# Reordering a software pipeline over four engines: second tokens a step later, transposes between two halves of a projection

## Chip, cores and metric

The kernel runs on one core of a Trainium2 chip. The metric is the device time of one execution in microseconds, as the median of several; lower is better. Two times of this kernel that differ by less than about 0.5% can't be told apart.

## What is computed

A small transformer layer over 16 sequences of 128 tokens, model width 192: embedding with LayerNorm, causal attention of 6 heads on low-rank projections with rotary embedding, and a feed-forward part of width 768 whose weights are first mixed from masks. All in fp32.

```python
h = tok_table[ids] + seg_table[seg] + pos_table          # (16, 128, 192)
h = layernorm(h) * gamma + beta
x = layernorm(h)                                          # "first tokens", x1
q, k, v = x @ qA @ qB, x @ kA @ kB, x @ vA @ vB           # 6 heads of 32
q, k = rope(q), rope(k)
p = softmax(causal(q @ k.T / sqrt(32)))
h = h + (p @ v) @ o_w
x = layernorm(h)                                          # "second tokens", x2
h = h + gelu(x @ W0.T + b0) @ W1.T + b1                   # W0, W1: weights times coefficient masks
```

## The kernel before

**Tiles.** One sequence (128 tokens on 128 partitions, 192 columns) is one "row" of the program; there are 16, `b` = 0 to 15. `H` holds all of them in SBUF. The feed-forward part works on groups of four sequences (512 columns), in six chunks of 128 hidden columns.

**Pipeline.** `pipeline(step, after)` runs `step(t)` and then `after(t)` for t from FIRST to LAST on every engine. A stage with offset d works at step t on row b = t - d, if that is one of the 16. The offsets stand at the top of the file: GATHER -5, EMBED -4, STAT0 and AGGR0 -3, NORM0 and STAT1 -2, AGGR1 and TOKENS -1, PROJ 0, SCORE 1, VALUES, OUT and NORM2 2, TOKENS2 3. So a sequence passes through some eight steps, and a step does a piece of work for each of several sequences. There is no planner: the order of the work on each engine is the order of the `if is_row(t, ...)` blocks of its `step`, written by hand, and engines work in order; a wait holds back everything behind it on the same engine. Semaphores count finished rows.

**A step of the loop, engine by engine, before the change.**

- TensorE (`block.tensor`): projection of row t into `qkv` in two halves (L861 on 128 rows, L865 on 64 rows); causal fill and scores of row t-1 (L879, L883); transposes of the reciprocal sums `rinv_wide` of row t-2 (L893); transposes of `x2` of row t-3 into `ps_ow` (L900); transposes of `H` of row t+1 into `ps_v` (L910, L911); values of row t-2 (L922); transposes of `qk` of row t (L932); output projection of row t-2, also into `ps_ow` (L948); transposes of the probabilities of row t-1, in place in the score banks (L959).
- DVE (`block.vector`): rotation of row t in two products (`cos_part` L610, `sin_part` L612); maximum of row t-1 (L622); the two differences that make the low parts of `x2T` (L632, L633, `x2_done`); statistics of the embedding; `oT` (L646); the two instructions of the first normalisation (L653, L656); aggregates (L664, L671); addition of the attention to `H` (L676, `h1_done`); reciprocal (L683); embedding (L696); second and first statistics (L702, L707); second aggregate (L714).
- ScalarE (`block.scalar`): value copy (L487), `rinvT` (L492), `x2T` (L497), `x1T` (L505), six exponentials (L468), `qkT` (L525), `pT` (L532), `x2` (L541).
- GpSimd (`block.gpsimd`): addition that ends the rotation (L367), gather of row t+5 (L329), low parts of the weights (L350, L355), inverse deviations (`inv_std`, a sum L340 and a power L342) for AGGR1, AGGR0, the spread of the reciprocals (L392), and the inverse deviation and `nbias` (L402) of row t-2.

**Around the loop.** Steps 0 and 1 also make the coefficients of the weights; before step 2, TensorE waits for all of them (`coef_done` at t == VALUES - 1), and ScalarE copies them at the start of the next step behind a prefill of `H` (L451). Steps 12 to 16 multiply the weights (`mix_weights` on DVE), and split them into high and low parts (ScalarE, GpSimd). From step 16 on the first group's six hidden chunks (`hidden`, L843; GELU L477; `split_hidden` L739 and L741 on DVE) are put between the last steps' work. After the loop, `overlapped(g)` runs the chunks of group g+1 between the results of group g (L970, L972), beginning with `hidden(g + 1, 0, ...)`.

## Time and profile before

| What | Value |
| --- | --- |
| Time, median of 3 runs | 210.47 us (209.82 to 210.82) |
| The profiled execution's own time | 210.03 us |
| Its span, first to last instruction | 208.2 us |
| TensorE matmuls busy | 188.5 us (91%) |
| TensorE weight loads busy | 135.3 us (65%) |
| DVE busy | 142.2 us (68%) |
| ScalarE busy | 116.4 us (56%) |
| GpSimd busy | 104.4 us (50%) |
| Mean granted clock of TensorE | 0.966 |
| Chain that ended last, by engine | TensorE 44%, ScalarE 16%, GpSimd 15%, DVE 13%, issue 10% |

"Busy" counts the time in which an instruction was on the engine, also where it was stretched by something else. The chain that ended last is followed back from the last instruction to what released each one. A view of waits lists who stood idle and whose signal ended that. In a timeline, neighbouring instructions of one line are merged (x4), the first number is the start, the second the time from the first's start to the last's end; a start of the next group can lie before that end, since instructions are pipelined. Square brackets hold the idle time of the engine before the group and what ended it. PE is TensorE, ACT ScalarE, POOL GpSimd.

### The profile page before, as it was taken

To read this page: it belongs to the slowest core of one execution; us is meant where nothing else is said; L and a number is where in the kernel's file an instruction comes from. 1 tells how busy PE (TensorE), PEld (TensorE's weight loads), DVE (VectorE), ACT (ScalarE), POOL (GpSimd) and SP (SyncE) were. 2 spreads that over 40 slices of the span, in tenths; PEclk is the share of its full clock that TensorE was granted. 3 is DMA by queue.
4 is the path that set the end of the run, shared out by engine and by line. 5 is a ranking of instruction groups with operands and counts; after the bars stand their busy time and mean duration, and the time that the engine had idled before them with its cause. 6 is when DMAs were issued, how large, how long until landed. Compare 5 with 4: busy or idle time off the path is not lost.

```text
span 208.2 us, 4009 instructions
## 1 busy us (share of the span) xinstructions
PE 188.5 (91%) x1301; PEld 135.3 (65%) x1301; DVE 142.2 (68%) x384; ACT 116.4 (56%) x366; POOL 104.4 (50%) x187
## 2 busy tenths in 40 slices
PE   7988967999899999999999898869889999999874
PEld 5745634566566656665666566548568998989774
DVE  3777061578877977797778676854488688587762
ACT  2556255368766966786687579875862322232100
POOL 7668162557777787768743947764232104003300
PEclk9999597699999999999999999999999999999999
DMA  5275101011011101110100000000000002020021
GB/s 159 77 205 134 15 2 19 0 20 24 1 21 19 19 6 19 19 20 2 19 3 0 5 3 0 0 0 3 0 0 3 2 2 76 0 79 0 0 94 57
DMA packets 6502, 5.86 MB, mean 28 GB/s; under 512 B 841, under 2 KB 6105, under 8 KB 6482
## 3 DMA queue, kind: packets, MB, share of 16 engines
q1 hardware_dynamic: 4194, 3.65, 5.9%
q0 software_dynamic: 1920, 1.57, 5.1%
q10 hardware_dynamic: 368, 0.39, 0.7%
q8 instruction: 10, 0.16, 0.4%
q14 instruction: 10, 0.08, 0.1%
HBM read 4.03 MB, written 1.57 MB: 27 GB/s over the span
## 4 chain that ended last, share of the span: by engine, by line
PE 44%; ACT 16%; POOL 15%; DVE 13%; issue 10%; POOLq 0%; DVEq 0%; ACTq 0%
POOL rstd L342 8%; PE ps_qkv L843 7%; PE ps_s L970 6%; PE ps_x L843 4%; PE ps_s L792 4%; ACT x L541 4%; PE ps_qkv L861 3%; POOL ve L340 3%; PE ps_s L972 3%; ACT p L468 3%; DVE oT L646 2%; ACT v_sb L487 2%; PE ps_pv L970 2%; POOL nbias L402 2%; ACT x2T L497 2%
## 5 line engine op out<-in xcount | busy, mean ns | idle before, releaser
L468 ACT ACTIVATE p<-ps_s,nmax 128x128 f32<-128x128 f32 x96 | 33.9, 380 | 0.0
L342 POOL TENSOR_TENSOR rstd<-ve,half_neg 128x1 f32<-128x1 f32 x48 | 28.4, 592 | 3.9 <-POOL ve L340 0.2
L610 DVE SCALAR_TENSOR_TENSOR cos_part<-ps_qkv,rstd,rope_sb 128x384 f32<-128x384 f32 x16 | 9.9, 617 | 25.9 <-PE ps_qkv L865 25.9
L417 POOL TENSOR_TENSOR H<-H,b 128x768 f32<-128x768 f32 x4 | 8.0, 2010 | 37.0 <-PE ps_pv L972 37.0
L329 POOL DMA_INDIRECT H<-in_tok_table,ids_seg_sb x16 | 24.2, 1512 | 4.4 <-issue 2.8
L367 POOL TENSOR_TENSOR qk<-cos_part,sin_part 128x384 f32<-128x384 f32 x16 | 16.0, 999 | 20.3 <-DVE sin_part L612 20.3
L970 PE MATMUL ps_s<-w_parts,hT_hi 128*128 128x384 f32 x72 | 21.9, 357 | 2.2 <-DVE hT_lo L741 1.3
L861 PE MATMUL ps_qkv<-wqkv,x1T 128*128 128x288 f32 x64 | 20.6, 448 | 2.2 <-ACT coef_b L463 1.4
L541 ACT ACTIVATE x<-H,nbias,rstd 128x192 f32<-128x192 f32 x16 | 8.8, 547 | 23.8 <-POOL nbias L402 23.8
L741 DVE TENSOR_TENSOR hT_lo<-h_act,hT_hi 128x512 fp32r<-128x512 f32 x24 | 21.2, 882 | 0.8
L468 ACT ACTIVATION_READ_ACCUMULATOR p<-ps_s,nmax 128x1 f32 x96 | 21.0, 219 | 0.0
L340 POOL TENSOR_TENSOR ve<-mv,eps_sb 128x1 f32<-128x1 f32 x48 | 11.1, 231 | 19.8 <-DVE mv L671 14.1
L477 ACT ACTIVATE h_act<-ps_qkv,b 128x512 f32<-128x512 f32 x16 | 10.8, 689 | 16.0 <-PE ps_qkv L843 14.9
L972 PE MATMUL ps_s<-w_parts,hT_lo 128*128 128x192 f32 x72 | 18.1, 251 | 0.0
L948 PE MATMUL ps_ow<-wo_sb,oT 96*128 96x192 f32 x64 | 14.6, 350 | 3.8 <-DVE oT L646 3.8
L843 PE MATMUL ps_qkv<-x2T,w_hi 128*128 128x512 f32 x48 | 16.8, 404 | 0.0
L739 DVE CAST hT_hi<-h_act 128x512 fp32r<-128x512 f32 x24 | 10.1, 422 | 9.5 <-PE ps_pv L972 8.9
L959 PE MATMUL ps_s<-ident,p 128*128 128x128 f32 x96 | 15.1, 283 | 1.5 <-ACT p L468 1.3
L622 DVE TENSOR_REDUCE nmax<-ps_s 128x6 f32<-128x768 f32 x16 | 15.3, 958 | 1.6 <-PE ps_s L883 1.6
L970 PEld LDWEIGHTS ps_s<-w_parts,hT_hi 128*128 128x128 f32 x72 | 13.5, 188 | 3.3 <-DVE hT_lo L741 2.6
L861 PEld LDWEIGHTS ps_qkv<-wqkv,x1T 128*128 128x128 f32 x64 | 11.9, 207 | 4.9 <-ACT coef_b L463 1.6
L948 PEld LDWEIGHTS ps_ow<-wo_sb,oT 96*128 96x128 f32 x64 | 10.0, 189 | 7.6 <-DVE oT L646 7.5
(134 smaller groups left out, 446.4 us busy)
## 6 DMA issues: line engine op xcount, KB each, us to landing
out<-H SPq DMA_DIRECT2D x3, 384.0 KB, 2.6
w<-in_w_proj SPq DMA_DIRECT2D x1, 576.0 KB
rows_sb<-in_rows_in SPq DMA_DIRECT2D x2, 192.0 KB, 4.2
w<-in_w_fc SPq DMA_DIRECT2D x1, 384.0 KB
w<-in_w_fc SPq DMA_DIRECT2D x2, 192.0 KB
out<-H SPq DMA_DIRECT2D x4, 96.0 KB, 1.6
H<-in_tok_table,ids_seg_sb POOLq DMA_INDIRECT x16, 3.6
proj_sb<-in_qkv_low_rank ACTq DMA_DIRECT2D x2, 108.0 KB, 3.3
```

Of the source, the lines that this page charges most:

```text
L329: pool.indirect_dma_start(out=row(H, b), out_offset=None, in_=tok_table, in_offset=bass.IndirectOffsetOnAxis(ap=ids_sb[:, b:b + 1], axis=0 ...
L340: pool.tensor_tensor(ve[k][:, :], mv[k][b % 2][:, 1:2], eps_sb[:, :], ALU.add).then_inc(ve_done[k], 1)
L342: pool.tensor_tensor(rstd[k][b % 2][:, :], ve[k][:, :], half_neg[:, :], ALU.pow)\
L367: pool.tensor_tensor(qk[:, :].rearrange("p (n s e) -> p s n e", s=2, e=HD // 2), halves(cos_part), halves(sin_part), ALU.add).then_inc(qk_ ...
L468: e = act.activation(p[:, h * T:(h + 1) * T], s_bank[h // 2][:, (h % 2) * T:(h % 2 + 1) * T], ACT.Exp, bias=nmax[:, h:h + 1], accum_out=rs ...
L541: act.activation(x2[:, :], row(H, b), ACT.Identity, bias=nbias[b % 2][:, :], scale=rstd[2][b % 2][:, :])\
L741: dve.tensor_tensor(hT["lo"][:, w], x, hT["hi"][:, w].bitcast(fp32), ALU.subtract)\
L843: mm = pe.matmul(dst, lhsT(part, k, r), rhs(part, k, r), start=(i == 0), stop=(i == len(PARTS) - 1))
L861: pe.matmul(qkv[:, i * QKV:(i + 1) * QKV], x1T[:, 0:T], wqkv[:, i * QKV:(i + 1) * QKV], start=True, stop=False, skip_group_check=True)
L948: mm = pe.matmul(ps_ow[:, 0:D], oT[:, c * T:(c + 1) * T], wo_sb[:, c * D:(c + 1) * D], start=(c == 0), stop=(c == 1))
L970: pe.matmul(ps_y[r][:, 0:2 * D], hT["hi"][:, w], w1_parts[:, 2 * m * D:(2 * m + 2) * D], start=(m == 0), stop=(m == HC - 1), skip_group_ch ...
L972: mm = pe.matmul(ps_y[r][:, 0:D], hT["lo"][:, w], w1_parts[:, 2 * m * D:(2 * m + 1) * D], start=False, stop=(m == HC - 1), skip_group_chec ...
```

## The change

No arithmetic changes; the same instructions are issued, in other places. It does these things:

1. **Offsets.** AGGR0 goes from -3 to -2, so aggregate, inverse deviation and first normalisation of a row are in the same step (up to step 0 the old distance is kept by extra blocks on STAT0). NORM2 and TOKENS2 go from 2 and 3 to 3 and 4: the second tokens are made, transposed and copied one step later; the loop has one more step. The transposes of the probabilities and `pT` get an offset of their own, PROBS = 2: they are made in the step after the scores.
2. **TensorE's order:** first half of the projection, transposes of the probabilities (row t-2), second half, transposes of `x2` (row t-4), of `rinv_wide`, causal fill and scores, values, transposes of `H`, of `qk`, output projection. The `x2` transposes also wait for `h1_done` (the addition has read `ps_ow`). The output projection of row b waits for `x2_done` of b - 1 rows.
3. **ScalarE's order:** `qkT`, `pT`, `x2T`, `rinvT`, `x2`, values, high parts of the weights, `x1T`, exponentials.
4. **DVE's order:** rotation, maximum, `oT`, `x2T` differences, aggregates 0 and 1, statistics of the embedding, addition to `H`, first normalisation, embedding, reciprocal, statistics, second aggregate, products of the weights.
5. **GpSimd's order:** the inverse deviation of AGGR0 before that of AGGR1.
6. **Weights and first group.** The products of the weights are spread over steps 10 to 16. The chunks of the first group are put at other places of steps 16 to 19.

```diff
-AGGR0 = -3
+AGGR0 = -2
...
+PROBS = 2
 VALUES = 2
 OUT = 2
-NORM2 = 2
-TOKENS2 = 3
+NORM2 = 3
+TOKENS2 = 4
...
-SPLIT_STEPS = {12: range(0, 1), 13: range(1, 3), 14: range(3, 6), 15: range(6, 9), 16: range(9, NCOEF)}
+SPLIT_STEPS = {10: range(0, 1), 11: range(1, 2), 12: range(2, 3), 13: range(3, 5), 14: range(5, 7), 15: range(7, 9), 16: range(9, 11)}
...
-HID_PE = {"values": {DRAIN - 1: range(0, 1)}, "probs": {DRAIN - 1: range(1, 2)},
-          "behind": {DRAIN - 1: range(2, 3), DRAIN: range(3, HC)}}
-HID_ACT = {"inverse": {DRAIN: range(0, 3)}, "behind": {DRAIN: range(3, HC)}}
-HID_DVE = {DRAIN: range(0, HC - 2), DRAIN + 1: range(HC - 2, HC)}
+HID_PE = {"values": {DRAIN - 1: [0], DRAIN: [3]}, "probs": {DRAIN - 1: [1], DRAIN: [4]}, "turned": {DRAIN: [2]},
+          "behind": {DRAIN + 1: [5]}}
+HID_ACT = {"first": {DRAIN: [0]}, "inverse": {DRAIN: [1, 2], DRAIN + 1: [4]}, "behind": {DRAIN: [3], DRAIN + 2: [5]}}
+HID_DVE = {"first": {DRAIN: [0]}, "second": {DRAIN: [1]}, "behind": {DRAIN: [2], DRAIN + 1: [3], DRAIN + 2: [4, 5]}}
```

The places on GpSimd and TensorE, cut to what is moved:

```diff
+                if t > 1 and is_row(t, AGGR0):
+
+                    b = t - AGGR0
+                    inv_std(0, b)
                 if is_row(t, AGGR1):
...
-                if is_row(t, AGGR0):
-
-                    b = t - AGGR0
+                if t <= 0 and is_row(t, STAT0):
+
+                    b = t - STAT0
                     inv_std(0, b)
...
+                if is_row(t, PROBS):
+
+                    b = t - PROBS
+                    for h in range(HEADS):
+                        if h in (0, 4):
+                            pe.wait_ge(p_done, 2 * b + 1 + h // 4)
+                        mm = pe.transpose(s_bank[h // 2][:, (h % 2) * T:(h % 2 + 1) * T],
+                                          p[:, h * T:(h + 1) * T], ident[:, :])
+                    mm.then_inc(pT_ps, 1)
+                for m in HID_PE["turned"].get(t, ()):
+                    hidden(0, m, m)
+                if is_row(t, PROJ):
+
                     for i in range(2):
                         rows, k = slice(64 * i, 64 * (i + 1)), 2 - i
...
+                if is_row(t, TOKENS2):
+
+                    b = t - TOKENS2
+                    pe.wait_ge(x2_norm, b + 1)
+                    pe.wait_ge(h1_done, min(b + 2, B))
+                    if b == B - 1:
+                        pe.wait_ge(x2_done, b)
...
                     pe.wait_ge(oT_done, b + 1)
-                    if b >= 1:
-                        pe.wait_ge(x2_done, b)
+                    if b >= 2:
+                        pe.wait_ge(x2_done, b - 1)
+                    elif b == 1:
+                        pe.wait_ge(h1_done, 1)
                     else:
                         pe.wait_ge(wo_in, 16)
```

## Rows read from the trace of the kernel before

**Rows 1.** waits, 47 to 118 us: total us, times, longest

```profile
ACT x L541 <- POOL nbias L402: 16.9, 10, 1.9
```

**Rows 2.** timeline of TensorE, one step: start us, us, line, operation

```profile
84.88 0.92 PE L948 MATMUL ps_ow<-wo_sb,oT 96*128 96x192 f32 x4 [0.32 <-DVE oT L646]
85.63 0.91 PE L959 MATMUL ps_s<-ident,p 128*128 128x128 f32 x6
86.38 1.14 PE L861 MATMUL ps_qkv<-wqkv,x1T 128*128 128x288 f32 x4
87.44 0.76 PE L865 MATMUL ps_qkv<-wqkv,x1T 64*128 64x288 f32 x4
...
88.56 0.72 PE L883 MATMUL ps_s<-qkT 32*128 32x128 f32 x12
...
91.98 0.92 PE L948 MATMUL ps_ow<-wo_sb,oT 96*128 96x192 f32 x4 [0.31 <-DVE oT L646]
```

**Rows 3.** the same view of DVE: rotation of token 4, rotation of token 15

```profile
52.47 0.62 DVE L610 SCALAR_TENSOR_TENSOR cos_part<-ps_qkv,rstd,rope_sb 128x384 f32<-128x384 f32 x1 [1.07 <-PE ps_qkv L865]
...
131.95 0.62 DVE L610 SCALAR_TENSOR_TENSOR cos_part<-ps_qkv,rstd,rope_sb 128x384 f32<-128x384 f32 x1 [0.39 <-PE ps_qkv L865]
```

**Rows 4.** timeline of the drain: TensorE, DVE and GpSimd

```profile
135.47 0.92 PE L948 MATMUL ps_ow<-wo_sb,oT 96*128 96x192 f32 x4
...
148.36 0.92 PE L948 MATMUL ps_ow<-wo_sb,oT 96*128 96x192 f32 x4 [0.69 <-DVE oT L646]
...
150.10 0.18 DVE L714 BATCH_NORM_AGGREGATE mv<-bn 128x2 f32<-128x6 f32 x1
...
151.83 0.94 POOL L402 TENSOR_SCALAR nbias<-mv,rstd 128x1 f32<-128x1 f32 x1
...
154.07 0.47 PE L843 MATMUL ps_x<-x2T,w_hi 128*128 128x512 f32 x1 [0.23 <-ACT h_act L477]
```

**Rows 5.** timeline of TensorE where two small groups follow without a wait

```profile
125.42 0.42 PE L893 MATMUL ps_pv<-ident,rinv_wide 128*96 128x128 f32 x2
125.68 0.38 PE L900 MATMUL ps_ow<-ident,x 128*128 128x128 f32 x2
```

**Rows 6.** timeline of DVE in the step of rows 2

```profile
89.34 0.96 DVE L622 TENSOR_REDUCE nmax<-ps_s 128x6 f32<-128x768 f32 x1
...
90.48 0.29 DVE L632 TENSOR_TENSOR x2T<-ps_ow,x2T 128x128 fp32r<-128x128 f32 x1 [0.19 <-ACT x2T L497]
...
91.50 0.42 DVE L646 TENSOR_TENSOR oT<-ps_pv,rinvT 96x256 f32<-96x256 f32 x1
91.84 0.40 DVE L653 SCALAR_TENSOR_TENSOR H<-H,mv,rows_sb 128x192 f32<-128x192 f32 x1
...
93.30 0.38 DVE L696 SCALAR_TENSOR_TENSOR H<-seg_diff,seg_f,H 128x192 f32<-128x192 f32 x1
...
94.13 0.17 DVE L714 BATCH_NORM_AGGREGATE mv<-bn 128x2 f32<-128x6 f32 x1
```

**Rows 7.** timeline of GpSimd, step 0: addition before a gather, power behind

```profile
17.06 1.00 POOL L367 TENSOR_TENSOR qk<-cos_part,sin_part 128x384 f32<-128x384 f32 x1 [0.52 <-DVE sin_part L612]
...
20.16 0.57 POOL L342 TENSOR_TENSOR rstd<-ve,half_neg 128x1 f32<-128x1 f32 x1
```

**Rows 8.** timeline of GpSimd at the end of a step of the loop

```profile
94.90 0.18 POOL L340 TENSOR_TENSOR ve<-mv,eps_sb 128x1 f32<-128x1 f32 x1
...
95.81 0.26 POOL L402 TENSOR_SCALAR nbias<-mv,rstd 128x1 f32<-128x1 f32 x1
```

**Rows 9.** timeline of ScalarE in step 1, and TensorE's third projection

```profile
31.30 0.59 ACT L525 COPY qkT<-ps_x 96x512 f32<-96x512 f32 x1
...
32.66 0.83 ACT L451 COPY H<-pos_rope_sb 128x768 f32<-128x768 f32 x1
...
33.99 2.29 PE L861 MATMUL ps_qkv<-wqkv,x1T 128*128 128x288 f32 x4 [1.45 <-ACT coef_b L463]
```

**Rows 10.** the page's part 2: granted clock in 40 slices of 5.2 us

```profile
PEclk9999597699999999999999999999999999999999
```

More of the change, by code:

```diff
@@ L498, in step @@
                              ps_ow[:, 0:2 * T].rearrange("p (k n) -> p k n", k=2)).then_inc(x2_hi, 1)
+                if is_row(t, VALUES):
+                    b = t - VALUES
+                    act.wait_ge(rinvT_ps, b + 1)
+                    act.copy(rinvT[:, :], ps_pv[0:KH, 2 * T:4 * T]).then_inc(rinvT_done, 1)
+                for m in HID_ACT["inverse"].get(t, ()):
+                    gelu(0, m)
+                if is_row(t, NORM2):
+                    b = t - NORM2
+                    act.wait_ge(nbias_done, b + 1)
+                    if b >= 1:
+                        act.wait_ge(x2T_ps, b)
+                    act.activation(x2[:, :], row(H, b), ACT.Identity, bias=nbias[b % 2][:, :], scale=rstd[2][b % 2][:, :])\
+                       .then_inc(x2_norm, 1)
+                if is_row(t, PROJ):
+                    b = t - PROJ
+                    act.wait_ge(rope_parts, 2 * b + 2)
+                    act.activation(row(v_sb, b), qkv[:, 2 * D:3 * D], ACT.Copy, scale=rstd[1][b % 2][:, :]).then_inc(v_done, 1)
+                for n in SPLIT_STEPS.get(t - 1, ()):
+                    act.wait_ge(mixed, n + 1)
+                    if n < N0:
+                        w = chunk0(n // 2, n % 2)
+                        act.copy(w0_part["hi"][:, w], w0[:, w]).then_inc(w_hi, 1)
+                    elif n < N0 + HC:
+                        m = n - N0
+                        act.copy(w1_parts[:, 2 * m * D:(2 * m + 1) * D], w1[:, m * D:(m + 1) * D])\
+                           .then_inc(w_hi, 1)
                 if is_row(t, TOKENS):
@@ L634, in step @@
                                       ALU.subtract).then_inc(x2_done, 1)
[L635 to L658 removed]
+                for m in HID_DVE["second"].get(t, ()):
+                    split_hidden(0, m)
+                if t > 1 and is_row(t, AGGR0):
                     b = t - AGGR0
@@ L671, in step @@
                     dve.bn_aggr(mv[1][b % 2][:, :], bn[1][b % 2][:, :]).then_inc(stats[1], 1)
+                if is_row(t, STAT0):
+                    b = t - STAT0
+                    dve.wait_ge(emb_done, b + 1)
+                    dve.bn_stats(bn[0][b % 2][:, :], row(H, b)).then_inc(bn_done[0], 1)
                 if is_row(t, OUT):
@@ L697, in step @@
                            .then_inc(emb_done, 1)
+                if is_row(t, SCORE):
+                    b = t - SCORE
+                    dve.wait_ge(p_done, 2 * b + 2)
+                    if b >= 2:
+                        dve.wait_ge(rinv_spread, b - 1)
+                    dve.reciprocal(rinv[b % 2][:, :], rsum[b % 2][:, :]).then_inc(rinv_done, 1)
                 if is_row(t, OUT):
@@ L755, in between @@
                     mix_low_part()
-                for n in SPLIT_STEPS.get(t, ()):
-                    mix_weights(n)
-                for m in HID_DVE.get(t, ()):
+                for m in HID_DVE["behind"].get(t, ()):
                     split_hidden(0, m)
@@ L871, in step @@
                     keep_busy(WARM_COEF)
+                if is_row(t, TOKENS2):
[4 more added lines that the diff above has]
+                        pe.wait_ge(x2_done, b)
+                    for k in range(2):
+                        mm = pe.transpose(ps_ow[:, k * T:(k + 1) * T], x2[:, k * 64:k * 64 + 128], ident[:, :])
+                    mm.then_inc(x2T_ps, 1)
+                if is_row(t, VALUES):
+                    b = t - VALUES
+                    pe.wait_ge(rinv_spread, b + 1)
+                    if b >= 1:
+                        pe.wait_ge(oT_done, b)
+                    for c in range(2):
+                        mm = pe.transpose(ps_pv[0:KH, (2 + c) * T:(3 + c) * T], rinv_wide[:, c * KH:(c + 1) * KH], ident[:, :])
+                    mm.then_inc(rinvT_ps, 1)
                 if is_row(t, SCORE):
```

187 lines of the change are left out of this document (71 added, 116 removed).

## The prediction, made before the changed kernel ran

> **Forecast.** The kernel gets faster by about 4 us: some 206.7 us against 210.47 us, and the head, the token loop and the drain each give a part.
>
> **What bounds the kernel now.** I read the page's busy shares first and then its slices. TensorE is busy nine tenths of the time, but a busy TensorE still says nothing of what ends a step, so the next view was the table of waits in the middle of the token loop. There ScalarE waits in every step for `nbias` from GpSimd [rows 1]. The timeline of one step then shows a strict beat: the output projection (L948) starts at 84.88 and at 91.98, 7.10 us apart, and each time it waits for DVE's `oT` [rows 2]. The chain of waits, followed backwards through one step, goes round through all engines: DVE's aggregates, GpSimd's three inverse deviations and `nbias`, ScalarE's `x2`, value and 1/sum copies, the `x2T` copy, DVE's two `x2T` differences, then `oT`, the normalisation and again the aggregates. That ring of waits, not TensorE, is the 7.10 us. From the rotation of token 4 (52.47) to that of token 15 (131.95) the loop needs 79.48 us, 7.23 us a step: the last of them, which also prepare the weights, are slower than the beat [rows 3]. The head is a chain of single waits, the drain runs from the output projection of token 13 (135.47) to the first chunk of the second group (154.07) [rows 4], and the rest of the kernel, 54.1 us of the span, is a feed-forward part kept by TensorE, which the change does not touch.
>
> **Part 1, the ring is cut.** Second tokens (`x2`, its transposes, `x2T`) come one step later, so `nbias` is used only in the next step. ScalarE takes `qkT` and `pT` first, then `x2T`, 1/sum, and only then `x2` and the values. The old ring is gone. No instruction is added or removed in a step. What is late next is one of two new rings.
>
> *The DVE ring.* The output projection now waits for `x2_done` of token t-4, and DVE does those differences behind the maximum and `oT`. Behind this waiting instruction stands all of TensorE's next step; DVE's H addition, and with it the whole second half of DVE's order, waits for it too. Its length, from starts to starts [rows 2]: output projection 0.75, first half of the projection 1.06, the six transposes of the probabilities 0.70 (0.75 in the row, where the last two wait for the last exponential), second half and causal fill together 1.12, scores to the start of the maximum 0.78. Between them now stand the transposes of `x2` and of 1/sum: 0.26 each, by the one place where they run without a wait [rows 5], 0.52. On DVE [rows 6]: maximum 0.90 (0.96 long, the next instruction can start a little before its end), `oT` 0.34 from start to start, the two differences 0.30 each, and 0.06 to TensorE (91.50 plus 0.42 to 91.98). Sum 0.75 + 1.06 + 0.70 + 1.12 + 0.78 + 0.52 + 0.90 + 0.34 + 0.60 + 0.06 = 6.83 us. With every DVE duration at its full length, 0.15 for each small group on top of 0.25 (a wait satisfied late) and 0.15 for the handover it is 0.75 + 1.06 + 0.75 + 1.12 + 0.78 + 0.80 + 0.96 + 0.42 + 0.60 + 0.15 = 7.39 us.
>
> *The GpSimd ring.* AGGR0 moves from three steps ahead to two, so the aggregate, GpSimd's inverse deviation and the normalisation of one token now lie in the same step. Add and gather up to the next inverse deviation took 3.10 us with no wait in between (17.06 to 20.16), the power 0.57 [rows 7]. DVE then does two normalisations 0.40 each, less a little overlap, 0.78; embedding to the second statistics' aggregate 0.83, a reciprocal in between 0.10, the aggregate 0.17 [rows 6]. The handover to GpSimd I put at 0.15, then sum and power 0.91 (94.90 to 95.81) and `nbias` 0.26 [rows 8]; two more handovers 0.08. Sum 3.10 + 0.57 + 0.78 + 0.83 + 0.10 + 0.17 + 0.15 + 0.91 + 0.26 + 0.08 = 6.95 us. It holds while there are gathers, up to step 10; after that a shorter low part of the weights stands where the gather stood and the DVE ring decides. I take 6.95 us for the 11 steps, with 6.8 and 7.4 as the ends: 76.45 us, and 0.5 us for the first product of the weights, which now lies at the end of DVE's step 10 before the next rotation. Against 79.48 us that is **2.5 us less** (range 4.2 less to 2.4 more).
>
> ScalarE's copies of the weights now stand behind the value copy and beside TensorE's value products and transposes: nothing. If that cover were gone they would cost what they cost now, at most the 11 x 0.13 = 1.4 us by which the 79.48 us exceed eleven beats of 7.10. The other waits that move (`h1_done` before the `x2` transposes, `rinv_spread` from the step before) were satisfied 1 us and 0.2 us ahead by a schedule laid out from the same rows; the last is tight, but behind it lie only the fill, the scores and the DVE ring's second half, shorter than either ring.
>
> **Part 2, the head.** In step 1 ScalarE no longer copies `qkT` and `pT` between the last exponential and the prefill: 31.30 to 32.66, 1.36 us, and TensorE's third projection, which waits for `coef_b` behind them, can start at 32.63 instead of 33.99 [rows 9]. Part is given back: six transposes at the slow clock now lie inside that projection, ahead of the rotation, and from step 3 on the GpSimd ring counts from the third token's H addition, which gains only some 0.4 us. At the rotation of token 4 I expect **1.0 us less** (range 0 to 1.4). The rotation comes 0.1 us further before the output projection than now (that order is longer): plus 0.1 us.
>
> **Part 3, the drain.** From the output projection of token 13 to that of token 15 it is 12.9 us now [rows 4]. One chunk more lies before it, but ScalarE's late `pT` copies are partly covered by chunks: I take 12.8 (12.0 to 13.5). From there to DVE's last aggregate 1.74, from its start to the end of `nbias` 2.67, then `x2`, its transposes and the handovers 1.07 (152.77 to 154.07 without the last 0.23 of waiting): 18.3 us against 18.60, **0.3 us less** (1.2 less to 1 more). TensorE has finished chunk 5 by then, at about 16, and waits some 2 us: the chain from the last token is now bare.
> The 2.67 us hold a fact of their own: `nbias` took 0.94 there and 0.26 in the loop, while the first group's splits ran on DVE [rows 4, 8]. The Trainium skill (GPSIMD Engine Reference, Key points) says that GpSimd shares its SBUF interfaces with VectorE and contends with VectorE instructions that have two SBUF inputs or run in a 2-port mode. By that rule the split of chunk 2, which the change puts directly behind the last aggregate, slows the chain just as the old one did; without it `nbias` alone would be 0.7 us shorter and the time 206.0 us. The row agrees with the rule.
>
> **Sum.** 1.0 + 2.5 - 0.1 + 0.3 = 3.7 us off the profiled execution's own 210.03 us (span 208.2 and 1.8 around it): 206.3 us. That execution lies 0.4 us below the median of the three runs, 210.47 us, so the median comes to 206.7 us.
>
> **Rivals.**
> A. *The new rings are longer than I sum.* If the handovers cost part of what the long end says, a step is up to 7.2 us, as now: the loop gains nothing (11 x 0.25 = 2.75 us of the forecast are lost), head and drain remain: 209.4 us at most, 208.1 us halfway. For it: every number between two starts hides waits I can't see. Against: both rings come out below 7.0 from rows.
> B. *Slower: the wait for `x2_done` becomes the bound.* DVE's maximum, `oT` and differences, 1.9 to 2.1 us in one row before TensorE may go on, at the long end of every term and one more handover of 0.15: 7.54 us a step. Then 206.7 + 11 x 0.59 = 213.2 us. It decides from 7.39 us a step on. For it: TensorE already waits at this very place [rows 2], and `oT` and differences are in series. Against: it takes all ten terms at their upper end.
> C. *The clock.* In the loop's head TensorE stood for 1.45 us before 33.99, and that projection then took 2.29 us instead of 1.14, at the lower of its two levels, 1.2 GHz; the clock line shows 0.7 and 0.6 for the two slices of 5.2 us there, some 7 us at the lower level [rows 2, 9, 10]. The bare wait of 2 us at the end of the drain is of that kind. If the clock falls there, the first chunks of group 1 run at half speed: up to 3.5 us, 210.2 us, no change.
> D. *The change does little*, because each cut wait comes back one instruction later: the loop keeps its 79.48 us and the slow projection gives back the head's 1.0 us too: 206.7 + 2.5 + 1.0 = 210.2 us.
>
> **Chances.** Forecast (204.2 to 208.0 us) 0.58; A 0.17; B 0.08; C 0.09; D 0.05; faster than 204.2, should both rings be near 6.8 and the head keep all of its 1.36 us, 0.03. A measurement of this kernel can tell about 0.5% from no change, that is 209.4 and 211.5 us. Below lie the forecast, A and a part of C: 0.79; between, the most of C and D: 0.12; above, B and the rest: 0.09. The range that leaves 0.2 out goes from 204.2 to 209.8 us.
>
> **What would show it.** In the profile after: output projections 6.8 to 7.0 us apart in the loop, waiting for the DVE line of the differences and no longer for `oT`; `x2` on ScalarE without a wait of over 0.5 us; GpSimd's first sum after the gather without idle time; the third projection starting near 32.6; a wait of TensorE of 1 to 2 us before the last transposes of `x2`; granted clock 1.0 behind it. I am wrong if the beat is 7.1 us or more, if the score matmuls wait for `pT` (0.1 us of slack by my schedule), or if the clock falls in the drain.

## The result, and the profile after

The changed kernel takes 204.08 us (203.72 to 204.61, 4 runs) against 210.14 us of the one before (4 runs): a ratio of 0.9711, 95% interval 0.9673 to 0.975. It is 6.1 us faster, where 3.8 us were forecast, and lies 0.1 us below the range. The profiled execution took 203.72 us; its span is 201.9 us against 208.2.

The page: busy times, granted clock in 40 slices (now of 5.05 us), and the shares of the chain that ended last.

```profile
PE 181.5 (90%) x1301; PEld 137.9 (68%) x1301; DVE 139.7 (69%) x384; ACT 117.2 (58%) x366; POOL 105.6 (52%) x187
...
PEclk9999585899999999999999999999999999999999
...
PE 52%; POOL 21%; DVE 13%; issue 8%; ACT 4%; POOLq 0%; DVEq 0%
```

TensorE's share of the chain rose from 44% to 52%, ScalarE's fell from 16% to 4%: in most steps the chain no longer goes by the old ring's links on ScalarE (`x2`, values, 1/sum, `x2T`). The clock line still shows the two slow places in the head [rows 10].

Where the 6.3 us are is read from the same marks as before. First DVE, the rotations of tokens 2, 3, 4 and 15 [rows 3]:

```profile
37.42 0.62 DVE L647 SCALAR_TENSOR_TENSOR cos_part<-ps_qkv,rstd,rope_sb 128x384 f32<-128x384 f32 x1 [5.50 <-PE ps_qkv L896]
...
44.16 0.58 DVE L647 SCALAR_TENSOR_TENSOR cos_part<-ps_qkv,rstd,rope_sb 128x384 f32<-128x384 f32 x1
...
50.99 0.58 DVE L647 SCALAR_TENSOR_TENSOR cos_part<-ps_qkv,rstd,rope_sb 128x384 f32<-128x384 f32 x1
...
126.50 0.62 DVE L647 SCALAR_TENSOR_TENSOR cos_part<-ps_qkv,rstd,rope_sb 128x384 f32<-128x384 f32 x1 [0.21 <-PE ps_qkv L896]
```

The two of them that have no row yet of before:

```profile
37.59 0.62 DVE L610 SCALAR_TENSOR_TENSOR cos_part<-ps_qkv,rstd,rope_sb 128x384 f32<-128x384 f32 x1 [5.36 <-PE ps_qkv L865]
...
45.39 0.62 DVE L610 SCALAR_TENSOR_TENSOR cos_part<-ps_qkv,rstd,rope_sb 128x384 f32<-128x384 f32 x1 [1.07 <-PE ps_qkv L865]
```

Then TensorE: output projections of tokens 11, 12 and 15, and the last transposes of `x2`, 0.21 us ahead of the first chunk of the second group [rows 2, 4]:

```profile
116.49 0.89 PE L984 MATMUL ps_ow<-wo_sb,oT 96*128 96x192 f32 x4 [0.48 <-DVE x2T L677]
...
123.25 0.89 PE L984 MATMUL ps_ow<-wo_sb,oT 96*128 96x192 f32 x4 [0.39 <-DVE x2T L677]
...
142.63 0.81 PE L984 MATMUL ps_ow<-wo_sb,oT 96*128 96x192 f32 x4
...
147.54 0.44 PE L911 MATMUL ps_ow<-ident,x 128*128 128x128 f32 x2 [1.53 <-ACT x L523]
```

| Stretch | before | after | measured | forecast |
| --- | --- | --- | --- | --- |
| start to rotation of token 4 | 52.47 | 50.99 | -1.48 | -1.0 |
| to rotation of token 15, 11 steps | 79.48 | 75.51 | -3.97 | -2.5 |
| to output projection of token 13 | 3.52 | 3.50 | -0.02 | +0.1 |
| to first chunk of group 1 | 18.60 | 17.75 | -0.85 | -0.3 |
| to the end of the span | 54.1 | 54.1 | 0 | 0 |

The beat in steps 4 to 10 is 6.89 us (rotations at 50.99 and 92.35, six steps), in steps 11 to 15 it is 6.76 us (116.49 to 123.25) and less. The output projections of tokens 10 to 13 wait 0.38 to 0.58 us for L677, the second `x2T` difference, as the DVE ring has it. Those before start as shortly behind it (0.15 us), but TensorE has no idle time in front of them, and what went round in steps 4 to 10 is another chain. Followed back through one step of the changed kernel (start us, us, engine, tile, line):

```profile
74.18 1.64 POOL H L330
...
76.13 0.58 POOL rstd L343
...
76.73 0.43 DVE H L711
...
78.45 0.17 DVE mv L760
...
78.76 0.20 POOL ve L341
...
79.03 0.55 POOL rstd L343
...
79.68 0.26 POOL nbias L407
79.94 0.97 POOL qk L368
...
81.09 1.65 POOL H L330
```

This is the GpSimd ring of the forecast, link by link: gather, sum and power of the first inverse deviation, both normalisations (L711, L714), embedding (L735), reciprocal, statistics, second aggregate (L760), sum, power, `nbias`, the addition `qk`, and the next gather at 81.09: 74.18 to 81.09, 6.91 us, where the sum gave 6.95.

### The profile page after: what moved, and what is told of

It is laid out like the page before. It is cut to its first block, busy times and chain, and to the rows that moved or that the text cites. A ratio compares the mean times of both kernels' runs of the same rounds, so it can differ in the third digit from the quotient of the medians.

```text
span 201.9 us, 4025 instructions
## 1 busy us (share of the span) xinstructions
PE 181.5 (90%) x1301; PEld 137.9 (68%) x1301; DVE 139.7 (69%) x384; ACT 117.2 (58%) x366; POOL 105.6 (52%) x187
## 4 chain that ended last, share of the span: by engine, by line
PE 52%; POOL 21%; DVE 13%; issue 8%; ACT 4%; POOLq 0%; DVEq 0%
PE ps_qkv L861 8%; POOL H L330 7%; PE ps_s L997 6%; POOL rstd L343 6%; PE ps_qkv L879 5%; POOL qk L368 4%; PE ps_x L861 4%; PE ps_s L810 4%; PE ps_s L999 3%; PE ps_qkv L896 3%; PE ps_s L887 3%; PE ps_ow L984 3%; PE ps_pv L997 2%; POOL ve L341 2%; DVE H L711 2%
## 5 line engine op out<-in xcount | busy, mean ns | idle before, releaser
L631 DVE TENSOR_TENSOR hT_lo<-h_act,hT_hi 128x512 fp32r<-128x512 f32 x24 | 21.4, 894 | 0.8
L341 POOL TENSOR_TENSOR ve<-mv,eps_sb 128x1 f32<-128x1 f32 x48 | 16.9, 353 | 8.0 <-DVE mv L760 6.0
L629 DVE CAST hT_hi<-h_act 128x512 fp32r<-128x512 f32 x24 | 10.1, 423 | 10.4 <-PE ps_pv L999 9.5
L879 PEld LDWEIGHTS ps_qkv<-wqkv,x1T 128*128 128x128 f32 x64 | 12.5, 206 | 6.0 <-ACT coef_b L468 2.7
L984 PE MATMUL ps_ow<-wo_sb,oT 96*128 96x192 f32 x64 | 14.0, 342 | 2.1 <-DVE x2T L677 1.8
L503 ACT COPY pT<-ps_s 128x768 f32<-128x768 f32 x16 | 12.8, 798 | 5.2 <-PE ps_s L887 4.3
L887 PE MATMUL ps_s<-ident,p 128*128 128x128 f32 x96 | 15.6, 289 | 0.1
L887 PEld LDWEIGHTS ps_s<-ident,p 128*128 128x128 f32 x96 | 11.7, 146 | 5.0 <-ACT p L473 2.7
```

The lines of the kernel that those rows point to most:

```text
L341: pool.tensor_tensor(ve[k][:, :], mv[k][b % 2][:, 1:2], eps_sb[:, :], ALU.add).then_inc(ve_done[k], 1)
L631: dve.tensor_tensor(hT["lo"][:, w], x, hT["hi"][:, w].bitcast(fp32), ALU.subtract)\
L879: pe.matmul(qkv[:, i * QKV:(i + 1) * QKV], x1T[:, 0:T], wqkv[:, i * QKV:(i + 1) * QKV], start=True, stop=False, skip_group_check=True)
L887: mm = pe.transpose(s_bank[h // 2][:, (h % 2) * T:(h % 2 + 1) * T], p[:, h * T:(h + 1) * T], ident[:, :])
L984: mm = pe.matmul(ps_ow[:, 0:D], oT[:, c * T:(c + 1) * T], wo_sb[:, c * D:(c + 1) * D], start=(c == 0), stop=(c == 1))
```

## The experiments

Times are medians of device microseconds. The kernels were measured in groups, each beside the kernel before, whose median differs by up to 1.4 us from group to group (210.0 to 211.4 us), so ratios to it stand beside them. In the edits, a kernel is the changed one unless it says otherwise.

### Two rings

**e1: AGGR0 three steps ahead again.** It undoes one part and cuts the GpSimd ring.

```diff
-AGGR0 = -2
+AGGR0 = -3
...
-                if t > 1 and is_row(t, AGGR0):
-
-                    b = t - AGGR0
-                    inv_std(0, b)
...
-                if t <= 0 and is_row(t, STAT0):
+                if is_row(t, STAT0):
```

> The changed kernel with one part undone: AGGR0 stands three steps ahead again, so the aggregate, GpSimd's inverse deviation and the first normalisation of a token are no longer in one step. Theory of two rings: steps 4 to 10 of the changed kernel are kept by the GpSimd ring (6.89 us), steps 11 to 15 by the DVE ring (6.76 us). With the GpSimd ring cut, steps 4 to 10 fall to the DVE ring, 6.76 us: 6 x 0.13 = 0.8 us off, 203.3 us. Rival, TensorE or the value copy sets the beat in the early steps: no change, 204.1 us. Rival, the move of AGGR0 is itself what gained: 6.9 to 7.1 us a step, 204.1 to 206 us.

Measured: 204.87 us, ratio 0.9685 (0.9618 to 0.9753), the same as the changed kernel's. The beat in steps 4 to 10 stayed at 6.88 us. The chain that goes round is now the one of the DVE ring:

```profile
80.58 0.89 PE ps_ow L973 x4
...
84.82 0.69 PE ps_s L922 x12
...
87.46 0.56 PE ps_ow L973 x2
```

From one output projection (L973 here, 80.58) through both halves of the projection (L868, L885), the probabilities' transposes (L876), scores (L922), maximum, `oT` (L664) and the two differences (L672, L673) to the next at 87.46: 6.88 us. My expectation had it at 6.76 us, and by itself it is that long. The missing 0.12 us are a wait that the edit brought in: TensorE's weight loads (PEld) for the transposes of 1/sum wait for GpSimd's spread of the reciprocals (L393), and this stands behind an inverse deviation (L341) that waits for its aggregate.

```profile
82.81 0.27 POOL L341 TENSOR_TENSOR ve<-mv,eps_sb 128x1 f32<-128x1 f32 x1 [0.84 <-DVE mv L711]
...
84.06 0.17 PEld L909 LDWEIGHTS ps_pv<-ident,rinv_wide 128*96 128x96 f32 x2 [0.16 <-POOL rinv_wide L393]
...
119.14 0.24 PEld L909 LDWEIGHTS ps_pv<-ident,rinv_wide 128*96 128x96 f32 x2
```

The wait of TensorE is 0.15 to 0.16 us in each of steps 5 to 10 and 0.3 to 0.5 us in the three steps behind them, where GpSimd waits up to 1.20 us and a step takes 7.0 to 7.2 us. Where it is absent, a step takes 6.76 us: from the rotation at 49.55 to that at 56.31, and between the output projections at 115.84, 122.60 and 129.36. In the changed kernel no step from 4 on has it. So the first rival's number came (no change), but for none of the stated reasons: the edit cut one ring and made another as long. How much the GpSimd ring costs over the DVE ring alone was not measured here; the two lengths, 6.89 and 6.76, give an estimate of 0.13 us a step.

**e2: the two `x2T` differences ahead of the maximum.** It shortens the DVE ring.

```diff
+                if is_row(t, TOKENS2):
+
+                    b = t - TOKENS2
+                    hi = x2T[:, b * T:(b + 1) * T]
...
                 if is_row(t, SCORE):
 
                     b = t - SCORE
                     dve.wait_ge(s_ps, b + 1)
```

> The changed kernel with DVE's two x2T differences moved ahead of the maximum (they were behind oT), so that x2_done, for which the output projection waits, comes earlier. Theory of two rings: this shortens only the DVE ring, by some 0.3 us (the differences take 0.60, of which 0.37 fall into DVE's wait for the scores). Steps 4 to 10 stay at 6.89 us, because GpSimd's ring sets them; steps 11 to 15 fall from 6.76 to about 6.5: 1.2 us off, 202.9 us. Rival, one ring for all steps: all eleven fall, 3 us off, 201 us. Rival, TensorE is the bound already: no change.

Measured: 203.01 us, ratio 0.9602 (0.9529 to 0.9676). Steps 4 to 10 kept their 6.9 us: the GpSimd ring, which the edit leaves alone, still binds there. Steps 11 to 15 took 26.25 us instead of 26.80 (rotations 100.65 to 126.90 against 99.70 to 126.50): 0.55 us less, where 1.2 were expected. The other executions of this kernel took 202.15 to 203.63 us; the profiled one took 206.5, since in its last slices the granted clock fell once more (0.50 from 194 to 198 us), so the ratio leaves it out and nothing but the loop is read from it. How much the edit gains in time stays open: the ratios of e2 and of the changed kernel allow from 0 to some 4.6 us.

**e3: both.**

```diff
-AGGR0 = -2
+AGGR0 = -3
...
+                if is_row(t, TOKENS2):
+
+                    b = t - TOKENS2
+                    hi = x2T[:, b * T:(b + 1) * T]
```

> Both of the edits above together. Theory of two rings: more than the sum of the two, since each alone leaves the other ring in place: all eleven steps fall to about 6.5 us (TensorE's own sum), 3.5 us off in all, 200.6 us. Rival, the two edits add up: 2.0 us off. Rival, another ring near 6.75 us (value copy, pT): under 1 us off.

Measured: 200.26 us, ratio 0.948 (0.9421 to 0.9539). The eleven steps took 73.15 us (50.21 to 123.36), 6.65 us a step, in turn about 6.45 and 6.7. Steps 4 to 10, which neither edit moved by itself, took 6.57 us instead of 6.89 (50.21 to 89.63), 0.32 us less each. Two rings of about equal length do that: either edit alone leaves one of 6.9 us, the GpSimd ring in e2 and the DVE ring with its new wait in e1; both together leave what is next. Steps 2 and 3 gained as well, 0.7 us in the two.

**e11: 0.34 us more on GpSimd**, a spare copy ahead of the first inverse deviation in steps 2 to 10.

```diff
+                if 2 <= t <= 10:
+                    pool.tensor_copy(spare[:, :], pos_sb[:, :])
                 if t > 1 and is_row(t, AGGR0):
```

> The changed kernel with one spare GpSimd copy (128 x 192, about 0.34 us) ahead of the inverse deviation of AGGR0 in steps 2 to 10. Theory (GpSimd's ring binds in these steps, as long as DVE's): 8 or 9 steps become 0.3 us longer, 7.2 instead of 6.89 us: 2.4 to 3 us more, 206.7 us. Rival, GpSimd's ring has slack and the DVE ring alone binds (cutting GpSimd's ring alone brought no gain in these steps): less than 0.5 us more.

Measured: 206.66 us, ratio 0.9794 (0.9732 to 0.9855). The beat of steps 4 to 10 rose from 6.89 to 7.18 us (51.52 to 94.58 in six steps), 0.28 us more, where 0.3 were expected. From a gather's start to the end of the first power behind it, where the copy stands, it is 2.81 us instead of 2.52. The time rose by 2.6 us by the medians (2.4 to 3 were expected), by 1.7 by the ratios. The GpSimd ring binds, though e1, which cut it, brought nothing.

### Which part of the change gained in the loop

**e7: the kernel before with the delay of the second tokens alone**, and the waits this needs, every engine in its old order.

```diff
-NORM2 = 2
-TOKENS2 = 3
+NORM2 = 3
+TOKENS2 = 4
```

> The kernel before with one part of the change alone: second tokens (x2, its transposes, x2T) a step later, with the waits that this needs, every engine in its old order. Theory: this alone cuts the old ring through nbias, x2, x2T and oT; what is left in the old orders is a ring through the maximum, the exponentials and the transposes of the probabilities, about 6.6 to 6.9 us, so most of the loop's gain is there: 205.5 to 207 us. Rival, the new orders are what gains: the beat stays at 7.1 us or is longer, because the old orders put the probabilities' transposes and pT in front of the next scores: 209.5 to 211.5 us.

Measured: 210.55 us (10 runs), ratio 0.9995 (0.9961 to 1.0029): nothing in the time. In the trace the old ring is cut, and the beat of steps 4 to 10 is 7.08 us instead of 7.10:

```profile
77.38 0.92 PE ps_ow L953 x4
...
81.34 0.62 DVE sin_part L612
...
81.98 0.42 ACT v_sb L487
...
82.56 0.38 ACT x2T L497
...
83.98 0.43 DVE oT L646
...
84.46 0.92 PE ps_ow L953 x4
```

Output projection (L953 here, 77.38), projection (L865), `sin_part` (81.34), ScalarE's values, then `x2T` (82.56), and after DVE's differences `oT` (83.98) and the next output projection at 84.46. In the old ScalarE order the `x2T` copy stands behind the value copy, which waits for the rotation. Its instructions stand in the same order in the kernel before, so it was presumably there, 0.02 us shorter than the one that was cut. My expectation of 6.6 to 6.9 us missed it; I had followed only the exponentials' path.

The last five steps did gain: 35.42 us instead of 36.60 (rotations 94.97 to 130.39 against 95.35 to 131.95), 7.08 to 7.09 us each. In the kernel before, the chain there went by `nbias`, `x2` and the copies of the weights (L552), 0.81 us for two, and only then to the values:

```profile
124.78 0.55 ACT x L541
125.33 0.81 ACT w_hi L552 x2
```

With `x2` a step later the same copies, in the same place, are off the chain. From the rotation of token 4 to that of token 15 e7 took 77.91 us against 79.48, 1.6 us less. The drain gave it back: 0.7 us more up to the first chunk of the second group, and 1.4 us more behind it. TensorE waited 1.99 us for DVE's `x2T` differences (L633), and behind this wait the granted clock was 0.50, from 153 to 156 us:

```profile
152.94 0.65 PE L903 MATMUL ps_ow<-ident,x 128*128 128x128 f32 x2 [1.99 <-DVE x2T L633]
153.23 0.78 PE L843 MATMUL ps_x<-x2T,w_hi 128*128 128x512 f32 x1
```

That chunk's first pass took 0.47 us in the kernels before and after. So rival C of the forecast is real, though it came in e7 and not in the changed kernel.

**e10: the probabilities' transposes behind the second half of the projection** instead of between the halves.

```diff
                 if is_row(t, PROJ):
 
                     for i in range(2):
                         rows, k = slice(64 * i, 64 * (i + 1)), 2 - i
...
                     mm.then_inc(qkv_ps, 2)
+                if is_row(t, PROBS):
```

> The changed kernel with the transposes of the probabilities behind the second half of the projection instead of between the halves. Theory: the pT copy starts 0.7 us later, and the fill and scores wait for it (by the rows pT was ready 0.1 to 0.2 us ahead), so the DVE ring is 0.5 us longer in each of 11 to 13 steps: 210 us. Rival, the rotation gains 0.7 us and gives it on: no change, 204.1 us, the place between the halves is of no account.

Measured: 212.2 us (10 runs), ratio 1.0034 (1.0006 to 1.0061): the whole gain is gone, 2 us more than expected. The beat is 7.47 us, in the last steps too, and `pT` is in the ring:

```profile
74.71 0.81 ACT pT L503
...
75.66 0.49 PE ps_s L929 x3
...
81.33 0.82 PE ps_s L895 x6
...
82.18 0.81 ACT pT L503
```

The copy `pT` ends 0.81 us after 74.71, the causal fill (L929) starts 0.14 us after that, and the next `pT` can't start before the transposes (L895) end at 82.15. The half projection, 0.69 us of TensorE's own work, is the cover of this copy when it lies behind the transposes. The slack that the forecast put at 0.1 us was about right: the copy comes 0.69 us later and a step costs 0.58 us more.

**e6: the weight products in their old steps.**

```diff
-SPLIT_STEPS = {10: range(0, 1), 11: range(1, 2), 12: range(2, 3), 13: range(3, 5), 14: range(5, 7), 15: range(7, 9), 16: range(9, 11)}
+SPLIT_STEPS = {12: range(0, 1), 13: range(1, 3), 14: range(3, 6), 15: range(6, 9), 16: range(9, NCOEF)}
```

> The changed kernel with the weight products in the old steps 12 to 16 (1, 2, 3, 3, 2 of them) instead of spread over 10 to 16. Theory: what made the last steps slow before (7.8 and 7.5 us) was the place of ScalarE's copies ahead of the value copy, not the number of products per step; in the new order the old numbers cost at most 0.5 us per step in steps 13 to 15 where DVE has up to 1.3 us of products before the next rotation, and step 10 is 0.4 us shorter: 204.1 to 205.0 us. Rival, the spreading is what gained in the last steps: 205.5 us or more.

Measured: 204.51 us, ratio 0.9725 (0.966 to 0.979), loop 75.71 us (50.47 to 126.18) against 75.51. The spreading is worth 0.2 us. What freed the last steps, 7.8 and 7.5 us long before, is the delay of the second tokens: e7, with the old orders and the products in their old steps, has them at 7.09 us. The new orders took them to the 6.7 us of the DVE ring.

### The head

**e9: two spare ScalarE copies in step 1**, where `pT` and `qkT` stood before.

```diff
+                if t == 1:
+                    act.copy(spare[:, :].rearrange("p (j n) -> p j n", j=HPB), s_all)
+                    act.copy(spare2[0:KH, :].rearrange("p (j n) -> p j n", j=2), s_all[0:KH, 0:2, :])
                 if t in PREFILL:
```

> The changed kernel with two spare ScalarE copies of the sizes of pT and qkT (about 0.80 and 0.59 us long, from the score banks) put back in step 1 between the exponentials and the prefill, where the kernel before had its own. Theory (the head gained by the copies that left): the third projection starts 1.4 us later, near 34.0 us, and the rotation of token 4 comes 0.7 to 1.4 us later: 205.2 us. Rival, the head's gain came from the earlier end of the slow clock alone: the rotation of token 4 moves by less than 0.4 us.

Measured: 204.76 us, ratio 0.9698 (0.9648 to 0.9748), no slower than the changed kernel's ratio, although its profile showed the rotation of token 4 at 52.73, 1.74 us later. The times of the kernel before spread over 4 us in this group (209.77 to 213.73), so nothing follows from the ratio. It was timed again, more often, beside the changed kernel (**e13**, without an edit; **e14**, the edit of e9).

> The changed kernel once more, unedited, beside the next two on the same chip. If the head's time hangs on when the clock falls, the rotation of token 2 is not at 37.42 us again, but somewhere from 36.7 to 39.2, as in the edits that left the head alone; the beats of 6.89 and 6.76 us are the same to 0.03. If the head is fixed by waits, it is 37.4 again.

> The changed kernel with the two spare copies in step 1, once more and timed more often. Theory (the copies that left are worth their 1.36 us in the head): 1.0 to 1.5 us slower than the unedited one beside it. Rival (the head's gain was the clock's phase in one execution): less than 0.5 us slower.

Measured: e13 204.01 us, ratio 0.9708 (0.9681 to 0.9735); e14 205.36 us, ratio 0.9778 (0.9746 to 0.981). By the medians the copies cost 1.35 us, which is what the two of before took [rows 9]; by the ratios it is 0.2 to 2.7 us. So what left ScalarE in step 1 did reach the end, how much of it within these bounds.

The rest of the head is the clock. The third projection and the transposes behind it, first of the profiled execution, then of e13, the same kernel:

```profile
32.67 2.29 PE L879 MATMUL ps_qkv<-wqkv,x1T 128*128 128x288 f32 x4 [2.55 <-ACT coef_b L468]
34.76 1.48 PE L887 MATMUL ps_s<-ident,p 128*128 128x128 f32 x6
```

```profile
32.66 1.51 PE L879 MATMUL ps_qkv<-wqkv,x1T 128*128 128x288 f32 x4 [2.56 <-ACT coef_b L468]
33.95 1.49 PE L887 MATMUL ps_s<-ident,p 128*128 128x128 f32 x6
```

The start is the same, 32.67. Four passes take 2.29 us in one and 1.51 in the other, because in e13 TensorE's clock fell later: granted clock 1.00 up to 33 us and 0.74 from 33 to 34, against 0.64 from 30 to 31 us and 0.50 from then to 37 in the first. The six transposes ran at the lower level, 1.2 GHz, in both. The rotation of token 2 is at 37.42 and 36.75. From there to that of token 4 both need the same, 13.57 and 13.58 us: the chain of waits goes round by GpSimd already, and TensorE's clock no longer counts.

**e4: 16 idle matmuls in front of the wait for the coefficients.**

```diff
                 if t == VALUES - 1:
+                    for _ in range(16):
+                        pe.matmul(ps_qk[:, 0:WARM], warm_sb[:, 0:128], warm_sb[:, :], start=True, stop=True)
                     pe.wait_ge(coef_done, NCOEF)
```

> The changed kernel with 16 idle matmuls (256 columns, bf16, into a bank that is free there) in front of TensorE's wait for the coefficients before step 2, where it stood for 2.55 us and the granted clock was 0.5 for 7 us behind. Theory: the clock fell because TensorE stood, and the slow third projection is on the path; with the clock up, the rotation of token 2 comes 1.9 us earlier and all behind it too: 202.2 us. Rival, the clock falls anyway: 204.1 us. Rival, what was gained is given back by the GpSimd ring, which counts from the first normalisation: under 0.7 us off.

Measured: 202.7 us, ratio 0.9602 (0.9531 to 0.9674). The clock line keeps only its first slow place, and the projection runs at the upper level from the same start:

```profile
30.07 1.92 PE L1009 MATMUL ps_qkv<-warm_sb 128*128 128x256 bf16 x16
32.71 1.24 PE L879 MATMUL ps_qkv<-wqkv,x1T 128*128 128x288 f32 x4 [0.72 <-ACT coef_b L468]
```

The rotation of token 2 is at 35.34 instead of 37.42, that of token 4 at 48.93 instead of 50.99: all of the 2.06 us went through the rings. Against e13, whose clock fell later without a filler, it is 1.4 us. Also, only two of its four executions took that (201.72 and 201.73 us, granted clock 0.983 on average); the other two took 203.67 and 203.77, with 0.958, like the changed kernel. The profiled one is of the first kind; so the filler seems to hold the clock in some executions and not in others.

**e12: the same in the kernel before**, with 10 matmuls.

```diff
                 if t == VALUES - 1:
+                    for _ in range(10):
+                        pe.matmul(ps_qk[:, 0:WARM], warm_sb[:, 0:128], warm_sb[:, :], start=True, stop=True)
                     pe.wait_ge(coef_done, NCOEF)
```

> The kernel before with 10 idle matmuls in front of the wait for the coefficients before step 2. Theory: the slow clock behind that wait costs the kernel before about as much as the changed one (2.1 us there): rotation of token 2 at 35.5 instead of 37.59, 208 us against 210.4. Rival, the clock falls all the same, because TensorE also stood for 1.3 us before the transposes of the probabilities: no change.

Measured: 210.69 us (10 runs), ratio 1.0003 (0.9967 to 1.0038): nothing.

```profile
30.84 1.54 PE L959 MATMUL ps_s<-ident,p 128*128 128x128 f32 x6 [1.33 <-ACT p L468]
...
33.41 2.31 PE L982 MATMUL ps_qkv<-warm_sb 128*128 128x256 bf16 x10
35.52 2.07 PE L861 MATMUL ps_qkv<-wqkv,x1T 128*128 128x288 f32 x4
```

The clock had fallen before the filler came: the six transposes took 1.54 us (1.14 in the profile of the kernel before, without filler) after 1.33 us without work, and the filler ran at the lower level itself, 2.31 us for ten, and pushed the projection back from 33.99 to 35.52. The upper level was back sooner, at 37 to 38 us (granted clock 0.80) instead of 40: from the rotation of token 2 to that of token 3 it is 7.08 us (38.33 to 45.41) instead of 7.80. What was won there, 0.72 us, had been lost ahead of the rotation, 0.74 us. But here the clock had also fallen sooner, at 30 to 31 us (0.79) instead of 33 to 34 (0.73), so it isn't shown that the filler brought it back.

### The drain, and all together

**e5: DVE splits chunk 2 one step later.** In the changed kernel the split (L629, L631) starts beside GpSimd's last power and `nbias`:

```profile
144.67 0.18 DVE L760 BATCH_NORM_AGGREGATE mv<-bn 128x2 f32<-128x6 f32 x1
144.77 0.40 DVE L629 CAST hT_hi<-h_act 128x512 fp32r<-128x512 f32 x1
...
145.29 1.01 POOL L343 TENSOR_TENSOR rstd<-ve,half_neg 128x1 f32<-128x1 f32 x1
146.40 0.51 POOL L407 TENSOR_SCALAR nbias<-mv,rstd 128x1 f32<-128x1 f32 x1
```

```diff
-HID_DVE = {"first": {DRAIN: [0]}, "second": {DRAIN: [1]}, "behind": {DRAIN: [2], DRAIN + 1: [3], DRAIN + 2: [4, 5]}}
+HID_DVE = {"first": {DRAIN: [0]}, "second": {DRAIN: [1]}, "behind": {DRAIN + 1: [2, 3], DRAIN + 2: [4, 5]}}
```

> The changed kernel with one edit in the drain: DVE splits chunk 2 one step later, so that it no longer runs beside GpSimd's last inverse deviation and nbias. Theory (contention): beside the split the power took 1.01 us and nbias 0.51, against 0.55 and 0.26 in the loop; without it TensorE's last wait before the x2 transposes, 1.53 us, is 0.7 us shorter: 203.4 us. Rival, the two are slow there for another reason: the rows keep 1.01 and 0.51, 204.1 us. Rival, the later split delays a GELU: 204.5 us.

Measured: 203.53 us, ratio 0.9657 (0.9585 to 0.9728); the times can't tell it from the changed kernel. The trace can:

```profile
145.18 0.18 DVE L760 BATCH_NORM_AGGREGATE mv<-bn 128x2 f32<-128x6 f32 x1
...
145.77 0.55 POOL L343 TENSOR_TENSOR rstd<-ve,half_neg 128x1 f32<-128x1 f32 x1
...
146.42 0.50 POOL L407 TENSOR_SCALAR nbias<-mv,rstd 128x1 f32<-128x1 f32 x1
```

The power took 0.55 us instead of 1.01, and from the last aggregate's start to the end of `nbias` it was 1.74 us instead of 2.24. That is 0.5 us, of 0.7 expected: `nbias` still took 0.50, since the cast of chunk 2, now later, met it where in the changed kernel the cast of chunk 3 did. So a DVE split beside them is what makes these small operations long. The Trainium skill has such a rule (GPSIMD Engine Reference, Key points: shared SBUF interfaces, contention with VectorE instructions of two SBUF inputs or in a 2-port mode), and for the subtraction the traces agree with it. Both instructions of the split do it: in the changed kernel the power of 1.01 us ran beside the subtraction (L631, 145.20 to 145.89), which reads two tiles of SBUF, and in both traces the `nbias` of 0.50 us ran beside the cast (L629) alone, from 146.43 to 146.86 and from 146.42 to 146.87. The cast reads one tile; whether it ran in a 2-port mode no run here shows. The two `x2T` differences, which read one tile of SBUF and one of PSUM, ran beside the power of 0.55 us in e5 and cost it nothing.

**e8: four edits together** (e1, e2, e4, e5, as shown there), and **e15**, the same timed more often.

```diff
-AGGR0 = -2
+AGGR0 = -3
...
+                if is_row(t, TOKENS2):
+
+                    b = t - TOKENS2
...
+                    for _ in range(16):
...
-"behind": {DRAIN: [2], DRAIN + 1: [3], DRAIN + 2: [4, 5]}}
+"behind": {DRAIN + 1: [2, 3], DRAIN + 2: [4, 5]}}
```

> The changed kernel with four edits together: AGGR0 three steps ahead, differences ahead of the maximum, idle matmuls in front of the coefficients' wait, and the split of chunk 2 a step later. Theory: head, loop and drain are separate terms, so they add up: 3.5 us of the loop's, 2.1 of the head, 0.7 of the drain off 204.1: 198 us. Rival, the head's gain is given back in the faster loop (a ring's start counts from another place): 199.5 us.

> The version with four edits, timed more often: AGGR0 early, differences ahead of the maximum, idle matmuls before the coefficients' wait, split of chunk 2 later. Expected as before 0.938 of the kernel before, and 0.965 of the changed one beside it; its clock line stays up at 31 to 41 us, and so its times spread less.

Measured: e8 197.51 us, ratio 0.9382 (0.9301 to 0.9462); e15 197.46 us, ratio 0.9394 (0.9369 to 0.942), beside e13 with 204.01. That is 6.5 us below the changed kernel and 12.5 below the one before. e3 took off 3.8 us against the changed kernel; the other 2.7 are nearly what the traces of e4 (2.06) and e5 (0.5) gave. Parts in the loop, head and drain add up; only the two edits within the loop do not. e15's times spread over 0.4 us (197.32 to 197.71), e13's over 1.2 (203.06 to 204.22). Of the ten executions of e8 and e15, nine took 197.3 to 197.7 us, so the filler did its work more regularly here than in e4; one took 202.38 us, at a mean granted clock of 0.94.

## Why the forecast was right in kind and too small

The profile's 6.3 us exceed the forecast's 3.7 by 2.6 us: 1.4 in the loop, 0.5 in the head, 0.5 in the drain, 0.1 in the place of the rotation.

- **What bounds the kernel before**: right. The old ring through `nbias` is off the chain [rows 1]. It was incomplete: e7 shows a second ring of 7.08 us through the value copy, so that the delay alone leaves the beat of steps 4 to 10 as it was and the new orders are as necessary; it frees only the last five steps, 1.2 us. So Part 1's opening is right in that the move of `x2` cuts the old ring; that the step gets shorter by it needs ScalarE's new order too, which the forecast named but didn't price.
- **GpSimd ring**: right, 6.95 forecast, 6.91 in its chain and 6.89 on average. It set the pace from the rotation of token 2 on, and not only from step 4. Six steps at 0.06 less: 0.3 us.
- **DVE ring**: the sum, 6.83, is 0.07 above the 6.76 us that it takes where it binds alone, in the late steps and in e1. The failed step is the sentence after it: I wrote that the DVE ring decides from step 11 on, and still took the GpSimd figure, 6.95, for all eleven steps. The last four took 26.8 us, not 27.8: 1.0 us, the largest part of the loop's miss of 1.4. About half of it is this step (four times 6.83 would have been 27.3), the other half that these steps took 6.70 us on average. The product of the weights in step 10 cost 0.46 us (a step of 7.35), as forecast 0.5.
- **Head**: right in kind, 0.5 us more than forecast. Of the 1.36 us 1.32 came, and they were given back at first, as forecast: from the start of the third projection to the rotation of token 2 it is 4.75 us instead of 3.60, with the slow transposes in between, and that rotation is only 0.17 us earlier. The step that failed is the one on the next two steps, that the GpSimd ring would gain only some 0.4 us there. Before, step 2 ran through TensorE at its lower level, 7.80 us from rotation to rotation; now the GpSimd ring sets it, in which TensorE has no part, and it takes 6.74; step 3 takes 6.83 instead of 7.08. That is 1.31 us.
- **Drain**: 0.85 us instead of 0.3. Output projection of token 15 after 12.63 us (12.8 forecast), to the aggregate 2.04 (1.74: a split now stands in front of the addition), to the end of `nbias` 2.24 (2.67: `nbias` took 0.51 instead of 0.94), to the first chunk 0.84 (1.07: the chunk starts 0.21 us behind the start of the transposes, where before it waited past their end for a GELU; the forecast had taken off only the 0.23 us that show as idle). The failed step is `nbias`: it was put at its old 0.94 us beside the splits, and only one cast met it. The bare wait came as forecast, 1.53 us of an expected 1 to 2.
- **Rivals.** A, longer rings, and B, the slower case by the wait for `x2_done`, didn't come; TensorE waits at that place for 0.4 to 0.6 us only, and for four tokens. But e10 shows how near a slower case was, at another place: the `pT` copy, which the forecast named last, as 0.1 us of slack. C: the clock stayed up in the drain after the wait of 1.53 us, and the feed-forward part took its 54.1 us; in e7 it did fall there, and the part took 55.6. D didn't come: loop and head both gained.
- **The range** failed by 0.1 us because its lower end was built on a chance of 0.03 for both rings near 6.8. That the DVE ring alone decides the last four steps, as the forecast's own sentence had it, would have moved the end by 0.5 us, to 203.7.

## What to carry to other kernels

In a software pipeline over several engines, sum every closed ring of waits through one step, not only the one that the chain of waits shows: the second longest is what a cut leaves, and it may be 0.02 us shorter. Take for each part of the loop the ring that binds there. When an experiment that cuts a ring shows nothing, look whether its new order has brought in a wait of its own, and test the ring the other way, by lengthening it. When a change shows nothing in the time, read its stages: a gain in one can be eaten by another.

## What was not expected of the hardware

- Filler on TensorE paid off where it stood directly behind work, ahead of a wait: 16 idle matmuls gave 2.1 us in the profile of the changed kernel, and about that in two of four executions (e4). Ten of them behind 1.33 us without work, with the clock already down, gave nothing in the kernel before (e12).
- The clock's fall and return in the head move from one execution of the same kernel to the next: the same four passes took 2.29 and 1.51 us. Over the changed kernel and e1, e2, e5, e6, e11 and e13, which leave the work up to there as it is, the rotation of token 2 lies between 36.67 and 38.33 us.
- A wait of TensorE of 1.53 to 1.55 us in the drain, after dense work, left the granted clock at its upper level in nine profiles (changed kernel, e1, e4, e6, e9, e10, e11, e13, e14). One of 1.99 us at the same place was followed by the lower level (e7), and so were two of 0.93 and 1.28 us near the end of e2.
- A cast on DVE of 128x512 that reads one tile of SBUF stretched GpSimd's `nbias` on 128x1 from 0.26 to 0.50 us (changed kernel, e5).
